# Local attention: a block's weighted values in two steps, and new step orders on every engine

**Profiler page.** One profiled execution on the slowest core, in us unless ns is written; L12 is line 12 of the kernel. 1 busy time (PEld: TensorE's weight loads), 2 busy tenths in 40 slices (PEclk: granted clock), 3 DMA queues, 4 the chain that ended last, 5 costly groups with the idle time before them and its releaser, 6 DMA issues. The chain is left out here.

```text
span 1624.6 us, 37396 instructions
## 1 busy us (share of the span) xinstructions
PE 1334.3 (82%) x15421; PEld 920.8 (57%) x15421; DVE 1144.5 (70%) x2702; ACT 906.0 (56%) x1583; POOL 1099.4 (68%) x1116
## 2 busy tenths in 40 slices
PE   2688778456554699999995589999999999999986
PEld 1466566335443356666552366776667666676664
DVE  2888988578973678888751567777777777777753
ACT  2666656234443066777663456666666666666652
POOL 3888887168785356666533777777777777777750
PEclk9889989767787699999997899999999999999998
DMA  3000000000000111111102000000000000000000
GB/s 111 1 1 1 1 1 1 0 0 1 1 1 20 43 41 43 46 46 44 43 3 86 1 5 5 6 5 5 6 5 5 5 4 5 12 12 11 12 12 23
DMA packets 34652, 27.46 MB, mean 17 GB/s; under 512 B 14961, under 2 KB 32562, under 8 KB 34482
## 3 DMA queue, kind: packets, MB, share of 16 engines
q1 hardware_dynamic: 34482, 25.07, 4.9%
HBM read 8.02 MB, written 2.10 MB: 6 GB/s over the span
## 5 line engine op out<-in xcount | busy, mean ns | idle before, releaser
L2217 POOL TENSOR_TENSOR d_ss<-d_ss,mhalf 128x16 f32<-128x16 f32 x64 | 187.6, 2930 | 5.3
L1568 ACT ACTIVATE c_pt<-banks 128x512 f32<-128x512 f32 x256 | 140.0, 607 | 27.3 <-PE banks L1773 25.0
L2222 POOL TENSOR_TENSOR d_qa<-d_qa,d_qb 128x1024 f32<-128x1024 f32 x64 | 150.5, 2361 | 0.0
L2409 PE MATMUL banks<-d_wq,d_ht 128*128 128x512 f32 x256 | 128.2, 626 | 16.6 <-DVE d_qb L2098 9.8
L1669 PE MATMUL banks<-c_ks,c_qs 96*128 96x256 bf16 (+3 forms) x512 | 127.4, 319 | 9.0 <-DMA c_ks<-c_part 5.2
L1632 POOL TENSOR_SCALAR_AFFINE_SELECT c_pt<-c_pt 128x384 f32<-128x384 f32 x128 | 66.7, 521 | 96.3 <-ACT c_pt L1568 96.2
L433 POOL TENSOR_TENSOR a_yh<-a_yh,a_tp 128x511 f32<-128x511 f32 (+2 forms) x96 | 115.9, 1213 | 17.5 <-ACT a_tp L485 12.1
L2228 POOL TENSOR_TENSOR d_qn<-d_qa,d_ss 128x1024 f32<-128x1024 f32 x64 | 121.7, 1902 | 2.6 <-POOL d_qa L2222 0.4
L2294 ACT ACTIVATE d_sq<-banks 128x1024 f32<-128x1024 f32 x64 | 65.6, 1024 | 102.7 <-PE banks L2409 102.7
L2109 DVE TENSOR_REDUCE d_ss<-d_sq 128x16 f32<-128x1024 f32 x64 | 77.6, 1215 | 47.4 <-ACT d_sq L2294 47.4
L1773 PE MATMUL banks<-c_qs,c_ks 100*128 100x256 bf16 (+3 forms) x512 | 101.6, 303 | 8.2 <-DMA c_qs<-c_mhl 5.5
(11 more groups left out here) (296 smaller groups left out, 4227.1 us busy)
## 6 DMA issues: line engine op xcount, KB each, us to landing
c_qs<-c_part SPq DMA_DIRECT2D x96, 64.0 KB
c_ks<-c_part SPq DMA_DIRECT2D x192, 32.0 KB
out<-x SPq DMA_DIRECT2D x8, 256.0 KB, 2.6
d_hs<-y SPq DMA_DIRECT2D x64, 31.8 KB
d_w<-in_d_w SPq DMA_DIRECT2D x2, 857.0 KB, 6.3
d_wq<-in_d_wq SPq DMA_DIRECT2D x2, 832.0 KB, 6.3
c_qs<-c_mhl SPq DMA_DIRECT2D x64, 4.0 KB
d_hs<-y SPq DMA_DIRECT2D x48, 0.2 KB
```

Source lines behind the costliest of these rows:

```text
L1568: last = a.activation(PT[:, slot, block_at:block_at + 512], banks[:, at, :], ACT.Exp)
L2217: p.tensor_tensor(SS[:, 2, t, :], SS[:, 1, t, :], g["mhalf"][:, 0:2 * H2], ALU.pow)\
L2222: p.tensor_tensor(QA[:, t % 2, :], QA[:, t % 2, :], QB[:, t % 2, :], ALU.add)\
L2409: last = pe.matmul(banks[:, at + c, :], HT[:, t * P:(t + 1) * P], wqkv(i, c))
```

**Timings so far.**

| | before |
|---|---|
| three runs | 1630.23 us median (1625.28 to 1633.12) |
| profiled execution | 1626.39 us, span 1624.6 us |
| TensorE busy (PE) | 1334.3 us, 82% of the span |
| VectorE (DVE), GpSimd (POOL), ScalarE (ACT) busy | 70%, 68%, 56% |
| 1250 to 1350 us: PE, DVE, ACT, POOL busy | 97.0, 70.9, 65.4, 75.9 us of 100 |
| 1570 to 1610 us (end of the local stage): PE busy | 28.9 us of 40 |
| transfer of shifted tokens (`d_hs<-y`) in the chain at the end | 3.24 us |

**Reference program.**

```python
for l in range(2):
    h = shift_token(x)                     # half of the columns from the token before
    q, k, v = split(h @ wqkv)
    q, k = l2norm(q) * qs, l2norm(k) * ksc
    q, k = rotary_xpos(q, k)
    # each window of 64 queries sees its own and the previous window
    sim = where(mask, -max, q * 8 @ k.T)
    o = softmax(sim) @ v
    x = x + o @ wo
    h = layernorm(shift_token(x)) * lg + lb
    a, g = split(h @ w1 + b1)
    x = x + (a * gelu(g)) @ w2 + b2
```

**Change tried.**

`attend` now issues the first half of a block's products only; the second half is the new piece `attend_rest` with the wait on `half_ps` in front. The lists of all engines and the BANK table are others, the greatest lag on TensorE is 3 instead of 2, and the waits of the pieces follow from the new order (some twenty differ). The matmuls and the other operations are the same.

```diff
-TENSOR_ORDER = [(0, "turn_in"), (1, "scores", 3), (1, "scores", 2), (0, "project", 1), (1, "turn_max"),
-                (0, "project", 0), (1, "weigh", 0), (1, "weigh", 2), (1, "weigh", 1), (1, "attend", 0),
-                (1, "weigh", 3), (1, "attend", 1), (0, "project", 3), (0, "value", 0), (2, "norm"),
-                (1, "turn_o", 0), (0, "value", 1), (1, "attend", 2), (1, "attend", 3), (1, "turn_o", 1),
...
-                (0, "turn_q", 3), (0, "turn_k", 2), (0, "turn_q", 2), (2, "down")]
-VECTOR_ORDER = [(1, "maxima", 3), (1, "maxima", 2), (1, "split_max"), (0, "sum_squares", 1), (0, "rotate", 1),
...
-                (1, "add_out", 3), (2, "gate", 1), (2, "gate", 2), (2, "gate", 0), (1, "stats"), (0, "maxima", 0),
-                (0, "maxima", 1), (1, "scale"), (2, "add_down")]
...
+TENSOR_ORDER = [(1, "turn_k", 0), (3, "gate", 2), (2, "turn_o", 1), (2, "attend", 3), (1, "scores", 0),
+                (2, "attend_rest", 3), (1, "turn_k", 1), (2, "out", 1), (3, "up", 2), (3, "gate", 0),
+                (3, "gate", 1), (2, "turn_o", 3), (1, "value", 3), (2, "turn_o", 2), (1, "value", 2),
+                (2, "out", 3), (1, "turn_k", 3), (0, "turn_in"), (2, "out", 2), (1, "turn_q", 3), (3, "up", 1),
+                (3, "up", 0), (1, "scores", 1), (1, "turn_k", 2), (1, "turn_q", 2), (0, "project", 1),
+                (1, "scores", 3), (1, "scores", 2), (3, "down"), (1, "turn_max"), (0, "project", 0),
+                (1, "weigh", 0), (1, "weigh", 2), (1, "weigh", 1), (1, "attend", 0), (1, "attend_rest", 0),
+                (1, "weigh", 3), (1, "attend", 1), (1, "attend", 2), (1, "attend_rest", 1), (0, "project", 3),
+                (2, "norm"), (1, "turn_o", 0), (0, "value", 1), (1, "attend_rest", 2), (0, "turn_q", 1),
+                (0, "project", 2), (0, "value", 0), (0, "turn_q", 0), (1, "out", 0)]
+VECTOR_ORDER = [(2, "normalise", 3), (1, "maxima", 0), (2, "add_out", 1), (3, "gate", 2), (2, "add_out", 3),
+                (2, "add_out", 2), (3, "gate", 1), (3, "gate", 0), (1, "maxima", 1), (2, "stats"),
+                (1, "maxima", 3), (1, "maxima", 2), (1, "split_max"), (0, "sum_squares", 1), (3, "add_down"),
...
             def attend(i, t):
...
-                reach = (low, high) if t else (high,)
                 for h in range(4):
-                    first = [own(h, qs, h == 0) for qs in (low, high)] + [other(4 + h, qs, h == 0) for qs in reach]
+                    first = [own(t, h, qs, h == 0) for qs in (low, high)] + \
+                        [other(t, 4 + h, qs, h == 0) for qs in ((low, high) if t else (high,))]
                 for m in first:
                     m.then_inc(half_ps[t].sem, 1)
-                pe.wait_ge(half_ps[t].sem, half_ps[t].at(i))
+
+            def attend_rest(i, t):
+                if t == 0:
+                    pe.wait_ge(half_ps[0].sem, half_ps[0].at(i))
+                elif t == 1:
+                    pe.wait_ge(half_ps[1].sem, half_ps[1].at(i))
+                elif t == 3:
+                    pe.wait_ge(half_ps[3].sem, half_ps[3].at(i))
                 for h in range(4):
-                    own(4 + h, low, t == 0 and h == 0)
-                    last = own(4 + h, high, False)
-                    for qs in reach:
-                        last = other(h, qs, False)
+                    own(t, 4 + h, low, t == 0 and h == 0)
+                    last = own(t, 4 + h, high, False)
+                    for qs in (low, high) if t else (high,):
+                        last = other(t, h, qs, False)
                 last.then_inc(o_ps[t].sem, 1)
```

More of the change, by code:

```diff
@@ L1962 @@
[L1962 to L1973, removed]
@@ new lines @@
+SCALAR_ORDER = [(1, "take_k", 0), (2, "take_o", 1), (3, "gelu", 2), (1, "take_k", 1), (3, "gelu", 0),
+                (2, "take_o", 3), (2, "take_o", 2), (1, "take_v", 3), (3, "gelu", 1), (1, "take_v", 2),
+                (1, "take_k", 3), (0, "take_ht"), (1, "take_q", 3), (1, "take_k", 2), (1, "take_q", 2),
+                (0, "square", 1), (1, "take_max"), (0, "square", 0), (1, "exponentials", 0),
+                (1, "exponentials", 2), (1, "exponentials", 1), (1, "exponentials", 3), (0, "square", 3),
+                (2, "take_hn"), (1, "take_o", 0), (0, "take_v", 1), (0, "take_q", 1), (0, "square", 2),
+                (0, "take_v", 0), (0, "take_q", 0)]
@@ new lines @@
+POOL_ORDER = [(0, "power", 1), (2, "deviation"), (0, "add_turned", 1), (0, "unit", 1), (0, "add_turned", 0),
+              (0, "power", 0), (0, "unit", 0), (0, "add_turned", 3), (0, "power", 3), (0, "power", 2),
+              (0, "unit", 3), (0, "add_turned", 2), (0, "unit", 2), (2, "add_bias")]
+SYNC_ORDER = [(2, "shift", 1), (2, "shift", 3), (2, "shift", 2), (1, "shift", 0), (4, "store")]
+BANK = {("turn_k", 0): 5, ("gate", 2): 4, ("turn_o", 1): 1, ("attend", 3): 6, ("scores", 0): 2,
+        ("attend_rest", 3): 0, ("turn_k", 1): 1, ("out", 1): 0, ("up", 2): 5, ("gate", 0): 7, ("gate", 1): 6,
+        ("turn_o", 3): 4, ("value", 3): 0, ("turn_o", 2): 2, ("value", 2): 1, ("out", 3): 7, ("turn_k", 3): 2,
+        ("turn_in",): 3, ("out", 2): 4, ("turn_q", 3): 7, ("up", 1): 6, ("up", 0): 5, ("scores", 1): 0,
+        ("turn_k", 2): 4, ("turn_q", 2): 6, ("project", 1): 2, ("scores", 3): 4, ("scores", 2): 6, ("down",): 0,
+        ("turn_max",): 5, ("project", 0): 6, ("weigh", 0): 4, ("weigh", 2): 0, ("weigh", 1): 2, ("attend", 0): 4,
+        ("attend_rest", 0): 0, ("weigh", 3): 0, ("attend", 1): 2, ("attend", 2): 4, ("attend_rest", 1): 0,
+        ("project", 3): 6, ("norm",): 0, ("turn_o", 0): 3, ("value", 1): 1, ("attend_rest", 2): 0,
+        ("turn_q", 1): 0, ("project", 2): 2, ("value", 0): 6, ("turn_q", 0): 7, ("out", 0): 0}
@@ L2084, in rotate @@
                 at, tab = BANK["project", t], TABS[i // B]
[L2085 to L2089, removed]
+                if t == 2:
+                    v.wait_ge(qk_ready[0].sem, qk_ready[0].at(i))
+                    v.wait_ge(squares[2].sem, squares[2].at(i))
                 elif t == 3:
                     v.wait_ge(qk_ready[1].sem, qk_ready[1].at(i))
+                    v.wait_ge(squares[3].sem, squares[3].at(i))
                 for c in range(2):
@@ L2114, in maxima @@
                 if t == 0:
-                    v.wait_ge(s_ps[0].sem, s_ps[0].at(i))
+                    if i <= 2:
+                        v.wait_ge(s_ps[0].sem, s_ps[0].at(i))
+                elif t == 1:
+                    v.wait_ge(s_ps[1].sem, s_ps[1].at(i))
                 elif t == 2:
@@ L2213, in power @@
             def power(i, t):
-                p.wait_ge(ss_ready[t].sem, ss_ready[t].at(i))
+                if t == 1:
+                    p.wait_ge(ss_ready[1].sem, ss_ready[1].at(i))
+                elif t == 2:
+                    p.wait_ge(ss_ready[2].sem, ss_ready[2].at(i))
+                elif t == 3:
+                    p.wait_ge(ss_ready[3].sem, ss_ready[3].at(i))
                 p.tensor_scalar(SS[:, 1, t, :], SS[:, 0, t, :], 1e-24, None, ALU.max).then_inc(floor[t].sem, 1)
@@ L2220, in add_turned @@
             def add_turned(i, t):
-                p.wait_ge(rotated[t].sem, rotated[t].at(i))
+                if t == 0:
+                    p.wait_ge(rotated[0].sem, rotated[0].at(i))
+                elif t == 1:
+                    p.wait_ge(rotated[1].sem, rotated[1].at(i))
+                elif t == 3:
+                    p.wait_ge(rotated[3].sem, rotated[3].at(i))
                 p.tensor_tensor(QA[:, t % 2, :], QA[:, t % 2, :], QB[:, t % 2, :], ALU.add)\
@@ L2227, in unit @@
                 p.wait_ge(summed[t].sem, summed[t].at(i))
+                if t == 0:
+                    p.wait_ge(rn_ready[0].sem, rn_ready[0].at(i))
+                elif t == 1:
+                    p.wait_ge(summed[1].sem, summed[1].at(i))
+                elif t == 2:
+                    p.wait_ge(summed[2].sem, summed[2].at(i))
+                elif t == 3:
+                    p.wait_ge(rn_ready[3].sem, rn_ready[3].at(i))
                 p.tensor_tensor(heads(QN[:, t, :], 2 * H2), heads(QA[:, t % 2, :], 2 * H2),
@@ L2231, in deviation @@
             def deviation(i):
-                p.wait_ge(ag_ready.sem, ag_ready.at(i))
+                if i >= STEPS - 3:
+                    p.wait_ge(ag_ready.sem, ag_ready.at(i))
                 p.tensor_scalar(RR[:, 0, :], AG[:, :, 1], EPS, None, ALU.add).then_inc(rr_eps.sem, 1)
@@ L2239, in add_bias @@
                     p.wait_ge(w_in[i // B], 16)
-                p.wait_ge(hn_ready.sem, hn_ready.at(i))
+                if i >= STEPS - 3:
+                    p.wait_ge(hn_ready.sem, hn_ready.at(i))
                 ys = Y[:, tokens(i), :]
@@ L2258, in shift @@
                 j = tokens(i, t)
-                if t == 1:
+                if t == 0:
+                    sp.wait_ge(y1_ready[0].sem, y1_ready[0].at(i))
+                elif t == 1:
                     sp.wait_ge(y1_ready[1].sem, y1_ready[1].at(i))
-                elif t == 2:
+                elif t == 3:
```

(144 more changed lines are left out.)

112 lines of the change are left out of this document (23 added, 89 removed).

**Estimate beforehand.** TensorE was taken as the limit, 96.97 of 100 us busy. Gains of 6, 4 and 7 us make 17 us, less 4 us for moved waits: 1630 - 13 = 1617 us, range 1604 to 1630 us.

**After the run.** Change in run time: +2.4%.

The changed kernel takes 1673.33 us (median of 3 runs, 1667.68 to 1674.09) against 1630.23 us: a ratio of 1.0236, with a 95% interval from 1.0213 to 1.026. It is slower by 43 us. Its profiled execution has a span of 1666.0 us against 1624.6.

What follows compares the result with a forecast made beforehand.

Steps and rivals of the forecast that it cites:

- TensorE's idle time, 3% of a step: TensorE where the change acts: the same matmuls run afterwards, so only idle time, about 3% of the 42 us step, can be won.
- TensorE's waits between the two halves of a block's products: In attend on TensorE: second halves no longer directly follow first halves for blocks 1, 2 and 3, winning 6 of 7.9 us.
- The wait of project 1 for its input HT: On TensorE: project 1 comes seven steps after turn_in instead of right behind it, winning 4 us.
- turn_max, the step that failed first: TensorE's wait for split_max: down replaces project 1 as cover, about 10.5 us on either side from out 2, winning 7 us.
- one way to the other side: Shift lands late, stats holds VectorE, turn_max waits 2 us more per step: 1652 us; slower by over 0.5% had chance 0.09.
- filling and the end come out even: Start and end of the stage: lag of three leaves less ready work at first, more for holes at the end; even.
- some twenty moved waits: Waits moved by the new order, here and there: 4 us back, an estimate without a row.

**Why the prediction was wrong.**

I predicted 1617 us and a gain; the change costs 43 us (1673.3 against 1630.2).

**The main cause.** The new orders crowd VectorE between the shift transfers (which bring half of the tokens' columns from the token before) and scale (which normalises the tokens into `d_hn`), and TensorE, which needs what comes out of this queue, has to wait for its end. Two costs make it. Scale meets GpSimd's long operations and stands still beside them, so that it takes 5.9 us a step and not 2.5. And stats, which takes the mean and variance in front of it, waits 1.8 us a step for transfers that start too late. With scale moved to where GpSimd is in its pow, the kernel took 1651.1 us in place of 1673.3; with stats and scale reading the unshifted columns, and so waiting for no transfer, 1641.4; with both, 1628.6, and TensorE's idle time in the fifteen steps between the first and the last copy of the maxima went from 52.1 to 20.9 us, less than the 28.0 of before. The change had made these steps 32.7 us longer in all; the three runs made them 18.2, 25.4 and 38.1 us shorter again.

Point by point:

- I took TensorE's idle time, 3% of a step, as all that could be won. TensorE is the limit, but this bound holds for a gain only, and the idle time grew from 28.0 to 52.1 us. Nor was the busy time fixed: the same matmuls took 614.4 us before, 606.9 with the old orders and only the split of attend, and 623.0 in the changed kernel.
- For TensorE's waits between the two halves of a block's products I counted 6 of 7.9 us as won. In the profile they fell from 7.9 to 0.2 us, with another 3.7 us inside attend that it lays to nothing it shows. By the starts of the matmuls the products went from 86.0 to 78.2 us in fifteen steps, 7.8 us less, so the term was about right in size. But I took a wait to cost what the profile calls idle. The products start every 0.06 us and at such a wait pause for 0.38 us, of which 0.17 are idle and the rest is the last ones running out. That is why the split alone, in the old orders, won 16 us (1616.9 against 1633.0): its stops fell from 59 to 13.
- The wait of project 1 for its input HT, 4 us: right; it is gone.
- **turn_max, the step that failed first.** turn_max on TensorE waits for split_max on VectorE. I took both sides of this race, from out 2 on, for 10.5 us and so counted 7 us won. In the trace out 2 ends at 1241.12 us, TensorE is through with down at 1250.46 (9.3 us) and split_max at 1251.61 (10.5 us). VectorE's side was as I had it, TensorE's was 1.2 us shorter, and what I took for a tie, with the cover of down just enough, became a wait of some 1.5 us in every step: 25.1 us in place of 10.5.
- **Scale, the step that was missing.** I looked at where stats had gone and not at where scale had gone, and so put TensorE's wait for it in norm at nothing; it measured 22.9 us, where 4.2 us in the last step were all before. Scale moved from a stretch in which GpSimd was idle to one in which it adds and multiplies 1024 columns. The rows of the kernel before could not show it as a cost, since scale cost 2.5 us there; only the two new orders side by side do.
- I had named one way to the other side: the shift transfers land late and turn_max waits 2 us more a step. It was there, but it is one of two costs, at a wait for split_max 0.8 us a step larger (25.1/16 against 10.5/14) and not 2 us.
- That filling and the end come out even: nearly. The end behind the last copy is 1.7 us longer, the start up to the first copy 3.6 us.
- For some twenty moved waits I took 4 us: small ones are small indeed (2.4 us for the outputs of normalise in fifteen steps). A third cost comes with the large ones: TensorE's clock. It was granted in full (2.4 GHz) from 1000 to 1550 us before; in the changed kernel it falls to its lower level (1.2 GHz) for a few us now and then after the longer idle times. Four of the fifteen steps are 46.1 to 46.3 us long where most others take 44.8; that is some 6 us of the 32.7 us. The rows show one such stretch, and the lower level inside it:

```profile
1300.00:1320.00 20.00, 17.86 (x389) 12.88 (x380) 17.32 (x38) 11.68 (x16) 19.24 (x12) 0.91 0.01 3
```

```profile
1312.00:1314.00 2.00, 2.00 (x6) 0.77 (x4) 2.00 (x7) 0.76 (x2) 1.83 (x2) 0.50 0.06 12
```

The mean of the 20 us is 0.91 of full speed, and the fall follows a wait of norm of 1.8 us that ends at 1310.7 us; this is part of why the busy time grew to 623.0 us. With both causes taken away no more than 616.1 is left.

Left open: how the 22 us that the early scale won divide between the standstill itself and scale's new place. The durations (0.31 us against 0.64 to 0.82) show the standstill; that the move also puts scale in front of rotate 1 costs time in the same run (11.7 us of waits), so 22 us is what this move won and not the price of the standstill. Open too is what else the new orders cost: with both causes taken away the kernel took 1628.6 us, and the old orders with the split 1616.9.

**What to carry to other kernels.**

When the orders of several engines change, lay the new neighbours of every `tensor_scalar` of VectorE that reads and writes SBUF beside GpSimd's list: here one of 0.3 us lasted until the end of the add or multiply of 1024 columns that it met, up to 2.4 us. A wait that is the first of several doors out of one in-order queue is no measure of what can be won: moving stats behind split_max took 18 us off TensorE's wait for split_max and nothing off the time (1672.1 us), while stats and scale without the wait for the transfers took 32 us off it. A wait in the middle of a stream of short matmuls costs more than its idle time: 0.3 us here for 0.17 us idle. Test a part of a change alone as well: the split of attend alone is good for 16 us, and the new orders that came with it cost three and a half times that (1673.3 against 1616.9 us).

**What was not expected of the hardware.**

- Two operations of 0.31 us on VectorE took 1.62 and 2.38 us beside GpSimd's multiply and add of 1024 columns, each ending within 0.1 us of it; beside GpSimd's pow of 2.9 us on 16 columns the same operation took 0.30 to 0.36 us, and all eight of a step did with scale moved there.
- Products of 64x64 by 65 columns that start every 0.06 us paused for 0.38 us at a wait for the ones just issued, of which the profile counts 0.17 us as idle. With 59 such stops 3600 products took 86.0 us from start to start, with 13 stops 72.5 us, at the same mean clock of 0.99.
